# A second buffer for the split rows of an expert pass, chosen by a register, with the turn two passes ahead and the split in a pass's second step

## The chip, the core and the metric

The kernel runs on one core of one Trainium2 chip. The metric is the time of one execution in device microseconds, taken as the median of several runs. Engines are named as in the profile: PE is TensorE, with its weight loads apart as PEld; DVE is VectorE, ACT is ScalarE, POOL is GpSimd, SP is SyncE. Each engine has a sequencer that works through its program; PEldq, ACTq, DVEq and SPq are rows of these sequencers.

## What is computed

Two layers in a row over 4096 tokens (2 sequences of 2048) of 256 features: relative-position attention with 16 heads, then a mixture of 8 experts, of which each token uses two. Each is followed by a layer norm over a residual. The change touches the experts alone:

```python
probs = softmax(einsum('bsd,ed->bse', x, router_w)); token_probs, probs_idx = top_k(probs, 2)
gates = sum(token_probs[..., None] * one_hot(probs_idx, 8), axis=-2)
# for each of the 8 experts, with its gate g:
y = gelu(einsum('bsd,fd->bsf', x, wgw) + wgb)          # 1024 hidden units
h = y * (einsum('bsd,fd->bsf', x, w1w) + w1b)
out = einsum('bsf,df->bsd', h, w2w) + w2b
acc = acc + out * g[..., None]
```

## The kernel before, in words

Five stages follow each other, each a block in which every engine has its own program and all engines meet at the end: projections, attention, norm with router logits, routing, experts (`stage_experts`), combining. The routing stage sorts the tokens by expert into `scratch_xs` and leaves in `bounds` and `starts` how many passes each expert has and at which row each pass begins.

**A pass** (`blk`) takes 256 rows of one expert, or 128 in an expert's last one or two passes: 29 passes of 256 rows and 10 of 128 here (39 in all). `blocks` runs them as two register loops for each expert, one for the passes of 256 rows and one for those of 128; ahead of them each engine reads the expert's three bounds from memory into registers (`span` and `blocks`, lines 1261, 1262, 1268).

Every fp32 value is held as a sum of two fp16 halves, so each product is three fp16 matmuls (`HALVES`). In a pass, with f = 0 to 7 over eight groups of 128 hidden units:

- PE `gate_up(f)` (L1326) makes the gate and the up product, 12 matmuls with the rows' halves `xh` as the moving operand. I call it gate f.
- ACT takes the GELU of the gate into `act_out` (L1379); DVE multiplies with the up product into `hid` (L1453); ACT writes the high half of `hid` to `hh` (L1384), DVE the low half (L1458). The f-th of these stands on ACT after the GELU of f+1.
- PE `down_product(f)` (L1338) multiplies `hh` with the third weight into `ye_ps`, 6 matmuls (3 in a pass of 128 rows). It stands two steps behind the gate. I call it down f.
- For the next pass PE `turn_x` (L1315) transposes the loaded rows `xin` into PSUM `xe_ps`; ACT `turned_high` (L1366) writes the high half of `xh`, DVE `turned_low` (L1427) the low half.
- DVE adds the bias into `yout` (L1464), SP stores it and loads `xin` for a later pass (`move`).

The end of a pass before the change reads, on PE: gate 7, down 5, `turn_x(blk + 1)`, down 6, down 7. ACT's pass ends with the high halves 6 and 7 and `turned_high(blk + 1)`; DVE's with the low halves 6 and 7, `turned_low(blk + 1)` and `yout`. There is one `xh`, so the next pass's gate 0 waits for `x_low` of its own rows, and `turned_high` may only write when PE has read the old rows for gate 7:

```python
def gate_up(blk, f, par, rows):
    if f == 0:
        pe.wait_ge(x_low, blk + 2)
```

POOL splits the weights of the next expert in the meantime. The order on every engine is the order of the code. All waits are on semaphores, most on a count worked out from the register `blk`.

Of the kernel before, what the change touches and what calls it, by code (L numbers as in the profile page):

```python
# [62 lines left out]
def constants():  # L63

    half = DK // 2
    expo = np.arange(0, DK, 2, dtype=np.float32) / np.float32(DK)
    freq = (np.float32(1.0) / np.power(np.float32(10000.0), expo).astype(np.float32)).astype(np.float64)
    tok = np.arange(S, dtype=np.float64)
    rot = np.zeros((P, 4, S), np.float32)
    for r in range(P):  # L70
        d = r % DK
        w = freq[d % half]
        for k, base in ((0, 0.0), (2, float(S))):
            ang = (tok + base) * w
            own = -np.cos(ang) if d < half else np.cos(ang)
            rot[r, k] = own
            rot[r, k + 1] = np.sin(ang)
    ang = tok[None, :] * freq[:, None]
    p = np.concatenate([np.sin(ang), np.cos(ang)], 0)
    hi = p.astype(np.float16)  # L80
    lo = (p - hi.astype(np.float64)).astype(np.float16)
    pk = np.stack([hi, lo])
    r, s = np.meshgrid(np.arange(P), np.arange(P), indexing="ij")
    gt, lt, eq = ((np.where(m, 0.0, NEG)) for m in (r > s, r < s, r == s))
    mask = np.concatenate([gt, lt, eq], 1).astype(np.float32)
    ident = np.eye(P, dtype=np.float32)
    before = (r < s).astype(np.float32)
    order = np.tile(np.arange(E, 0, -1, dtype=np.float32), (P, NT))
    count = np.tile(np.repeat(np.arange(NBLK + 2, dtype=np.float32), E), (P, 1))
    return {"c_rot": rot, "c_pk": pk, "c_mask": mask, "c_ident": ident, "c_before": before, "c_order": order,  # L90
            "c_count": count}
# [936 lines left out]
def stage_route(nc, d, g, w, x1, logits, gates, slots, bounds, starts):  # L1028
# [5 lines left out]
    with ExitStack() as ctx:  # L1034
# [26 lines left out]
        count = sb("count", [P, NBLK + 2, E], F32)  # L1061
        late = sb("late", [P, NBLK + 2, E], F32)
        lates = sb("lates", [P, NBLK + 2], F32)
# [38 lines left out]
        def _(dve):  # L1102
# [82 lines left out]
            table = [P, NBLK + 2, E]  # L1185
# [26 lines left out]
def stage_experts(nc, d, g, w, bounds, starts):  # L1212
# [4 lines left out]
    with ExitStack() as ctx:  # L1217
# [14 lines left out]
        xh = sb("xh", [P, 2, CT, BLK], F16)  # L1232
# [42 lines left out]
        def _(sp):  # L1275
# [7 lines left out]
            def move(blk, rows):  # L1283
                sp.wait_ge(x_turned, blk + 2)
                load_x(first_row(blk + 2))
                own_row = first_row(blk, UNITS - 2)
                sp.wait_ge(y_ready, blk + 1 + 1)
                sp.dma_start(g["ys"][bass.ds(own_row, rows)].rearrange("(i p) n -> p i n", p=P), yout[:, 0:rows // P, :]
                             ).then_inc(y_out, 16)
# [7 lines left out]
            load_x(BLK)  # L1297
            with sp.Fori(0, E // 2) as pair:
                for par in range(2):
                    blocks(sp, pair * 2 + par, move)  # L1300
# [3 lines left out]
            sp.wait_ge(x_in, total * 16 + 32)  # L1304
# [3 lines left out]
        def _(pe):  # L1308
# [9 lines left out]
            def gate_up(blk, f, par, rows):  # L1318
                if f == 0:
                    pe.wait_ge(x_low, blk + 2)  # L1320
                pe.wait_ge(hidden, blk * FT + f + 1)
                for n in range(2):
                    for ct in range(CT):
                        for k, (wp, xp) in enumerate(HALVES):
                            at = ct * F + f * P
                            last = nc.tensor.matmul(gu[:, f % 4, n, 0:rows], wh[:, par, n, wp, at:at + P],  # L1326
                                                    xh[:, xp, ct, 0:rows],
# [17 lines left out]
            turn_x(0)  # L1345
            with pe.Fori(0, E // 2) as pair:
                for par in range(2):
# [3 lines left out]
                    def multiply(blk, rows):  # L1351
# [4 lines left out]
                        turn_x(blk + 1)  # L1356
# [6 lines left out]
        def _(act):  # L1363
            def turned_high(blk):
                act.wait_ge(x_turned, blk + 1)
                nc.scalar.activation(xh[:, 0], x_ps[:, :, :], ACT.Copy).then_inc(x_high, 1)  # L1366

            def expert(e, par, load):
# [6 lines left out]
                def gate(blk, rows):  # L1375
# [10 lines left out]
                    turned_high(blk + 1)  # L1386
# [37 lines left out]
        def _(dve):  # L1424
            def turned_low(blk):
                dve.wait_ge(x_high, blk + 1)
                nc.vector.tensor_tensor(xh[:, 1], x_ps[:, :, :], xh[:, 0], ALU.subtract).then_inc(x_low, 1)  # L1427
# [14 lines left out]
            with dve.Fori(0, E // 2) as pair:  # L1442
                for par in range(2):
# [5 lines left out]
                    def multiply(blk, rows):  # L1449
# [10 lines left out]
                        turned_low(blk + 1)  # L1460
# [92 lines left out]
def build(nc, d, out):  # L1553
    g = scratch(nc)
    with ExitStack() as ctx:
# [8 lines left out]
        starts = sb("starts", [P, NBLK + 2], I32)  # L1564
# [66 lines left out]
```

## Time and profile before

| | |
|---|---|
| median of 3 runs | 2852.05 us (2848.91 to 2854.41) |
| profiled execution, its time | 2851.87 us |
| profiled execution, its span | 2850.1 us |
| expert stage, first gate to last pass's end | 2113.5 to 2752.5 us of the span |
| PE busy / DVE / ACT / POOL, whole span | 85% / 71% / 51% / 35% |

The span is the time from the first to the last instruction in the trace; the 1.8 us between it and the execution's time lie around it. The trace gives for each instruction its start, its duration and what ended the idle time ahead of it.

### The profile page before, as it was taken

How to read it: one execution, taken by the hardware profiler on the slowest of the kernel's cores; microseconds unless marked ns; L12 is line 12 of the kernel's file. 1: busy time of each engine (PE TensorE's matmuls, PEld its weight loads, DVE VectorE, ACT ScalarE, POOL GpSimd, SP SyncE). 2: the span in 40 equal slices, each digit the busy share in tenths (PEclk: the TensorE clock that was granted, in tenths of full speed). 3: DMA queues.
4: the chain of work that ended last, by engine and by line, in shares of the span. 5: the costliest groups of instructions: out<-in, count | busy, mean ns of one | idle time of the engine just before them, and what ended most of it. 6: DMA issues, size and time to landing. Idle time of an engine off the chain costs nothing. (4 is left out here: it accounts for less than half of the span.)

```text
span 2850.1 us, 59083 instructions
## 1 busy us (share of the span) xinstructions
PE 2430.3 (85%) x18056; PEld 1262.1 (44%) x18057; DVE 2023.0 (71%) x4426; ACT 1463.7 (51%) x1957; POOL 1001.3 (35%) x1280
## 2 busy tenths in 40 slices
PE   5839999999999999999999999977038999999950
PEld 2403433433433433334333333336027777877740
DVE  4549998998998998998998999815324444444446
ACT  3403666666766666666666666652014444433320
POOL 6613432423423424324233233241662421233026
PEclk9857999999999999999999999988569999999985
DMA  8996011111111111111111010012332221120024
GB/s 221 230 154 229 21 42 36 29 34 36 34 35 29 35 34 29 35 38 36 27 38 37 24 38 22 1 37 87 111 120 71 79 71 58 50 72 28 31 61 141
DMA packets 167814, 180.64 MB, mean 63 GB/s; under 512 B 26392, under 2 KB 150296, under 8 KB 167448
## 3 DMA queue, kind: packets, MB, share of 16 engines
q1 hardware_dynamic: 140360, 116.04, 16.2%
q10 hardware_dynamic: 16896, 29.63, 3.5%
q0 software_dynamic: 10320, 31.99, 3.2%
q8 instruction: 126, 2.06, 0.3%
q14 instruction: 112, 0.92, 0.1%
HBM read 115.32 MB, written 61.87 MB: 62 GB/s over the span
## 5 line engine op out<-in xcount | busy, mean ns | idle before, releaser
L765 DVE TENSOR_REDUCE part<-mx_ps 128x1 f32<-128x512 f32 (+1 forms) x2048 | 1240.9, 651 | 132.5 <-PE mx_ps L538 105.6
L709 ACT ACTIVATE prob<-sc_ps 128x1024 f32<-128x1024 f32 x1024 | 992.4, 1021 | 465.8 <-PE sc_ps L563 275.9
L538 PE MATMUL mx_ps<-kmax,qop 96*128 96x512 f16 (+3 forms) x2400 | 712.0, 350 | 51.3 <-DMA qop<-scratch_qs 46.8
L575 PE MATMUL acc<-prob,vals 128*32 128x512 f32 x4096 | 547.0, 606 | 5.9 <-POOL prob L835 5.9
L538 PEld LDWEIGHTS mx_ps<-kmax,qop 96*128 96x128 f16 x2400 | 210.4, 98 | 594.4 <-DVE part L765 330.5
L807 POOL TENSOR_SCALAR_AFFINE_SELECT prob<-prob 128x256 f32<-128x256 f32 x256 | 103.8, 406 | 1010.2 <-ACT prob L709 1010.2
L1326 PE MATMUL gu<-xh,half 128*128 128x256 f16 (+1 forms) x3744 | 408.4, 264 | 23.0 <-issue 19.2
L1326 PEld LDWEIGHTS gu<-xh,half 128*128 128x128 f16 x3744 | 333.7, 99 | 69.5 <-issue 30.3
L563 PE MATMUL sc_ps<-qop,kexp 97*128 97x512 f16 (+3 forms) x1280 | 360.4, 347 | 3.9 <-ACT joint L709 0.8
L1453 DVE SCALAR_TENSOR_TENSOR hid<-gu,bcur,act_out 128x256 f32<-128x256 f32 (+1 forms) x312 | 140.3, 450 | 312.4 <-ACT act_out L1379 311.2
L560 PE MATMUL sc_ps<-qop,kexp 97*128 97x512 f16 (+3 forms) x1152 | 328.3, 348 | 3.4 <-ACT prob L709 2.9
L1379 ACT ACTIVATE act_out<-gu,bcur 128x256 f32<-128x256 f32 (+1 forms) x312 | 139.2, 446 | 356.9 <-PE gu L1326 355.8
L769 DVE CUSTOM_DVE_ANT_0 masked<-mx_ps,mask 128x384 f32<-128x384 f32 x512 | 281.5, 550 | 22.8 <-PE mx_ps L543 22.7
L1338 PE MATMUL ye_ps<-half,hh 128*128 128x256 f16 x1632 | 226.2, 273 | 28.1 <-DVE hh L1458 27.2
L709 ACT ACTIVATE joint<-sc_ps 128x1024 f32<-128x1024 f32 x128 | 124.6, 1021 | 165.0 <-PE sc_ps L568 164.1
L835 POOL TENSOR_TENSOR prob<-prob,joint 128x256 f32<-128x256 f32 x256 | 185.2, 724 | 21.3
L1338 PEld LDWEIGHTS ye_ps<-half,hh 128*128 128x128 f16 x1632 | 147.7, 98 | 71.4 <-DVE hh L1458 32.5
L1409 POOL CAST half<-raw 128x256 f16<-128x256 f32 x168 | 58.2, 400 | 340.4 <-PE ye_ps L1338 331.1
L543 PE MATMUL mx_ps<-kmax,qop 96*128 96x128 f16 x1536 | 175.3, 224 | 2.0
L543 PEld LDWEIGHTS mx_ps<-kmax,qop 96*128 96x128 f16 x1536 | 112.5, 99 | 139.9 <-DVE part L765 117.2
L807 POOL TENSOR_SCALAR_AFFINE_SELECT joint<-joint 128x1024 f32<-128x1024 f32 x128 | 137.3, 1094 | 68.1 <-ACT joint L709 67.6
L575 PEld LDWEIGHTS acc<-prob,vals 128*32 128x32 f32 x4096 | 80.8, 108 | 155.2 <-issue 137.5
(151 smaller groups left out, 2022.5 us busy)
## 6 DMA issues: line engine op xcount, KB each, us to landing
qop<-scratch_qs SPq DMA_DIRECT2D x480, 64.0 KB, 2.3
raw<-in_w ACTq DMA_DIRECT2D x16, 1024.0 KB, 10.0
scratch_xs<-zero POOLq DMA_DIRECT2D x23, 512.0 KB, 13.1
xin<-scratch_xs SPq DMA_DIRECT2D x41, 256.0 KB, 2.7
scratch_qs<-stg SPq DMA_DIRECT2D x16, 512.0 KB, 6.4
scratch_vs<-vst SPq DMA_DIRECT2D x32, 256.0 KB, 7.0
raw<-in_wg ACTq DMA_DIRECT2D x8, 1024.0 KB, 5.3
scratch_ys<-yout SPq DMA_DIRECT2D x29, 256.0 KB, 2.1
```

The costliest lines, as they stand in the source:

```text
L538: last = nc.tensor.matmul(bank[:, col:col + width], q(cls), kmax[0:NSPLIT, h, run[0] * P:run[0] * P + width], start=True, stop=True, skip_ ...
L543: last = nc.tensor.matmul(bank[:, n * P:(n + 1) * P], q(cls), kmax[0:NSPLIT, h, T * P:(T + 1) * P], start=(n == 0), stop=(n == 2), skip_gr ...
L560: last = nc.tensor.matmul(out[:, 0:split], k(t), q(HIGH, 0, split), start=True, stop=True, skip_group_check=True)
L563: last = nc.tensor.matmul(out[:, split:CH], k(t), q(LOW, split, CH), start=True, stop=True, skip_group_check=True)
L575: last = nc.tensor.matmul(acc[32 * h:32 * h + 32, :], vals[:, key_block(c, step), h, :], prob[:, (2 * step + h // 2) % NP, h % 2, :], star ...
L709: nc.scalar.activation(into, sc_ps[:, pair, :, :], ACT.Exp, scale=SCALE).then_inc(exped, 1)
L765: nc.vector.reduce_max(into, mx_ps[:, pos % NM, 0:width], AX).then_inc(slot_free, 1)
L769: nc.vector.tensor_tensor_reduce(out=masked[:, :], in0=mx_ps[:, pos % NM, 0:3 * P], in1=mask[:, :], scale=1.0, scalar=2 * NEG, op0=ALU.add ...
L807: return nc.gpsimd.affine_select(out=tile, in_=tile, pattern=blocks + [[-sign, P]], compare_op=op, fill=0.0, base=0, channel_multiplier=sign)
L835: nc.gpsimd.tensor_tensor(into, into, high[:, pair, :, cols], ALU.add).then_inc(joined, 1)
L1326: last = nc.tensor.matmul(gu[:, f % 4, n, 0:rows], wh[:, par, n, wp, at:at + P], xh[:, xp, ct, 0:rows], start=(ct == 0 and k == 0), stop=( ...
L1338: last = nc.tensor.matmul(y_ps[:, i, :], hh[:, f, hp, i * P:(i + 1) * P], wh[:, par, 2, wp, f * C:(f + 1) * C], start=(f == 0 and i == 0 a ...
```

## The change

`xh` gets a second buffer (2 KB more in each partition). The buffer of pass `blk` is `blk % 2`, worked out in registers, so ACT's and DVE's split and all 96 gate and up matmuls of a pass address `xh` through a register. With two buffers, PE turns the rows of pass `blk + 2` at the end of pass `blk` (and of passes 0 and 1 ahead of the loops), SP loads a pass further ahead, and ACT and DVE split the rows of pass `blk + 1` in the second step (f = 1) of pass `blk`. The table `starts` gets one more entry.

```diff
-        xh = sb("xh", [P, 2, CT, BLK], F16)
+        xh = sb("xh", [P, 2, 2, CT, BLK], F16)
...
             def move(blk, rows):
-                sp.wait_ge(x_turned, blk + 2)
-                load_x(first_row(blk + 2))
+                sp.wait_ge(x_turned, blk + 3)
+                load_x(first_row(blk + 3))
...
             load_x(BLK)
+            sp.wait_ge(x_turned, 2)
+            load_x(first_row(2))
...
+                buf = blk % 2
                 pe.wait_ge(hidden, blk * FT + f + 1)
...
-                                                    xh[:, xp, ct, 0:rows],
+                                                    xh[:, bass.ds(buf, 1), xp, ct, 0:rows].rearrange("p a n -> p (a n)"),
...
             turn_x(0)
+            turn_x(1)
...
-                        turn_x(blk + 1)
+                        turn_x(blk + 2)
...
-                nc.scalar.activation(xh[:, 0], x_ps[:, :, :], ACT.Copy).then_inc(x_high, 1)
+                nc.scalar.activation(xh[:, bass.ds(blk % 2, 1), 0].rearrange("p a c n -> p (a c) n"), x_ps[:, :, :], ACT.Copy
+                                     ).then_inc(x_high, 1)
...
-                    turned_high(blk + 1)
+                        if f == 1:
+                            turned_high(blk + 1)
...
-                nc.vector.tensor_tensor(xh[:, 1], x_ps[:, :, :], xh[:, 0], ALU.subtract).then_inc(x_low, 1)
+                buf = lambda half: xh[:, bass.ds(blk % 2, 1), half].rearrange("p a c n -> p (a c) n")
+                nc.vector.tensor_tensor(buf(1), x_ps[:, :, :], buf(0), ALU.subtract).then_inc(x_low, 1)
...
-                        turned_low(blk + 1)
+                            if f == 1:
+                                turned_low(blk + 1)
```

[...]

PE, start of a pass of 256 rows, before the change:

```order
L1269 ISA
L1321 ISA
L1326 MATMUL gu<-xh,half 128x256 x12
L1321 REGISTER_ALU
L1326 MATMUL gu<-xh,half 128x256 x12
```

The same place in the changed kernel:

```order
L1269 ISA
L1324 ISA
L1329 ISA
L1329 MATMUL gu<-xh,half 128x256
L1329 ISA
L1329 MATMUL gu<-xh,half 128x256 x2
L1329 ISA
L1329 MATMUL gu<-xh,half 128x256
L1329 ISA
L1329 MATMUL gu<-xh,half 128x256 x8
L1324 REGISTER_ALU
```

Four register instructions are added, one ahead of gate 0's first matmul and three between its first five; they leave the four addresses of `xh` in registers, which the other gates of the pass use without further register work.

PE, entry into the experts (from the first transposes to the first bound that is read), as a difference:

```order
-L1307 UNCONDITIONAL_BRANCH
-L1315 MATMUL xe_ps<-idente,xin 128x128 x4
-L1346 UNCONDITIONAL_BRANCH
-L1346 ISA
+L1309 UNCONDITIONAL_BRANCH
+L1317 MATMUL xe_ps<-idente,xin 128x128 x8
+L1350 UNCONDITIONAL_BRANCH
+L1350 ISA
 L1261 ISA
 L1261 TENSOR_LOAD bounds
```

The transposes of pass 1 now stand ahead of the loop's entry and of the reading of the bounds.

ACT, first steps of a pass of 256 rows in the changed kernel (before, the rows of L1370 stood as one row of L1366 behind the pass's last `hh`):

```order
L1384 ACTIVATE act_out<-gu,bcur 128x256
L1384 ACTIVATE act_out<-gu,bcur 128x256
L1389 ACTIVATE hh<-hid 128x256
L1370 ISA
L1370 ACTIVATE xh<-xe_ps 128x512
L1384 ACTIVATE act_out<-gu,bcur 128x256
L1389 ACTIVATE hh<-hid 128x256
```

The split's high half stands between the high half of `hid` 0 and the GELU of gate 2; DVE's low half stands at the same place, between its low half 0 and its product 2.

## Rows read from the trace of the kernel before

**Rows 1.** The page: each engine's busy us, share and instructions.

```profile
PE 2430.3 (85%) x18056; PEld 1262.1 (44%) x18057; DVE 2023.0 (71%) x4426; ACT 1463.7 (51%) x1957; POOL 1001.3 (35%) x1280
```

**Rows 2.** Busy us (x instructions) by engine, then granted clock: expert stage.

```profile
2113.50:2752.50 639.00, 589.23 (x5532) 499.13 (x5532) 301.42 (x710) 261.94 (x673) 164.65 (x312) 0.98 0.17 59
```

**Rows 3.** Groups by line and form, expert stage: count, busy us, mean ns, idle.

```profile
L1326 PE MATMUL gu<-xh,half 128*128 128x256 f16 x2784 | 344.9, 279 | 22.1 <-issue 19.2 <-DVE xh L1427 2.9
L1326 PE MATMUL gu<-xh,half 128*128 128x128 f16 x960 | 63.5, 219 | 0.9 <-DVE xh L1427 0.9
L1366 ACT ACTIVATE xh<-xe_ps 128x512 f16<-128x512 f32 x39 | 22.6, 578 | 0.0
```

**Rows 4.** Timeline (start us, us, engine) where one 256-row pass follows another.

```profile
2148.89 1.21 PEld L1338 LDWEIGHTS ye_ps<-half,hh 128*128 128x128 f16 x12 [0.56 <-DVE hh L1458]
2148.99 0.43 DVE L1458 TENSOR_TENSOR hh<-hid,hh 128x256 f16<-128x256 f32 x1 [0.15 <-ACT hh L1384]
...
2149.47 0.69 DVE L1427 TENSOR_TENSOR xh<-xe_ps,xh 128x512 f16<-128x512 f32 x1
2150.29 3.83 PEld L1326 LDWEIGHTS gu<-xh,half 128*128 128x128 f16 x36 [0.20 <-issue]
```

**Rows 5.** Timeline where one 128-row pass follows another.

```profile
2177.14 0.22 PEld L1338 LDWEIGHTS ye_ps<-half,hh 128*128 128x128 f16 x3 [0.24 <-DVE hh L1458]
...
2177.28 0.69 DVE L1427 TENSOR_TENSOR xh<-xe_ps,xh 128x512 f16<-128x512 f32 x1 [0.19 <-ACT xh L1366]
2177.90 0.42 DVE L1464 TENSOR_TENSOR yout<-ye_ps,b 128x256 f32<-128x256 f32 x1
2178.10 2.01 PEld L1326 LDWEIGHTS gu<-xh,half 128*128 128x128 f16 x36 [0.73 <-issue]
```

**Rows 6.** PE's sequencer on the loop's line at the boundary of rows 4 (ns).

```profile
L1269 PEldq COMPARE_BRANCH  x1: 218/218/218, 2149.6 to 2149.6; - x1
L1269 PEldq FUSED_REGOPS  x1: 41/41/41, 2149.9 to 2149.9; - x1
```

**Rows 7.** Sequencer rows ahead of a gate at an expert's start (gate's load 2258.00).

```profile
L1268 PEldq FUSED_REGOPS  x2: 51/101/151, 2257.0 to 2257.4; - x2
L1269 PEldq FUSED_REGOPS  x1: 41/41/41, 2257.8 to 2257.8; - x1
2258.00 5.20 PEld L1326 LDWEIGHTS gu<-xh,half 128*128 128x128 f16 x36 [3.25 <-issue]
```

**Rows 8.** Timeline and PE's last register row at the entry into the experts.

```profile
2109.49 0.72 PEld L1315 LDWEIGHTS xe_ps<-idente,xin 128*128 128x128 f32 x4 [109.70 <-DMA b<-in_b]
2110.64 0.38 SPq L1280 DMA_DIRECT2D xin<-scratch_xs  x1
...
2112.74 0.68 DVE L1427 TENSOR_TENSOR xh<-xe_ps,xh 128x512 f16<-128x512 f32 x1
...
2113.55 5.73 PEld L1326 LDWEIGHTS gu<-xh,half 128*128 128x128 f16 x36 [3.33 <-issue]
...
L1269 PEldq FUSED_REGOPS  x1: 46/46/46, 2112.5 to 2112.5; - x1
```

**Rows 9.** Timeline of steps 1 to 3 of a 128-row pass.

```profile
2180.32 0.37 ACT L1379 ACTIVATE act_out<-gu,bcur 128x128 f32<-128x128 f32 x1
...
2180.72 0.35 DVE L1453 SCALAR_TENSOR_TENSOR hid<-gu,bcur,act_out 128x128 f32<-128x128 f32 x1
...
2180.99 0.28 DVE L1458 TENSOR_TENSOR hh<-hid,hh 128x128 f16<-128x128 f32 x1
...
2181.69 0.26 PEld L1338 LDWEIGHTS ye_ps<-half,hh 128*128 128x128 f16 x3
...
2182.95 0.22 PEld L1338 LDWEIGHTS ye_ps<-half,hh 128*128 128x128 f16 x3 [0.22 <-DVE hh L1458]
```

**Rows 10.** Timeline of steps 1 to 3 of a 256-row pass.

```profile
2155.34 0.42 DVE L1458 TENSOR_TENSOR hh<-hid,hh 128x256 f16<-128x256 f32 x1
...
2156.45 0.64 PEld L1338 LDWEIGHTS ye_ps<-half,hh 128*128 128x128 f16 x6
```

More of the change, by code:

```diff
@@ L88, in constants @@
     order = np.tile(np.arange(E, 0, -1, dtype=np.float32), (P, NT))
-    count = np.tile(np.repeat(np.arange(NBLK + 2, dtype=np.float32), E), (P, 1))
+    count = np.tile(np.repeat(np.arange(NBLK + 3, dtype=np.float32), E), (P, 1))
     return {"c_rot": rot, "c_pk": pk, "c_mask": mask, "c_ident": ident, "c_before": before, "c_order": order,
@@ L1060, in stage_route @@
         upto = sb("upto", [P, 2, 2, E], F32)
-        count = sb("count", [P, NBLK + 2, E], F32)
-        late = sb("late", [P, NBLK + 2, E], F32)
-        lates = sb("lates", [P, NBLK + 2], F32)
+        count = sb("count", [P, NBLK + 3, E], F32)
+        late = sb("late", [P, NBLK + 3, E], F32)
+        lates = sb("lates", [P, NBLK + 3], F32)
         r_ps = ctx.enter_context(nc.psum_tensor("r_ps", [P, 2, NT * E], F32))
@@ L1183, in _ @@
             aside(V.tensor_copy(bounds[:, 2 * E:3 * E], whole[:, :]))
-            table = [P, NBLK + 2, E]
+            table = [P, NBLK + 3, E]
             aside(V.tensor_tensor(tails[:, :], upto[:, u, 1], whole[:, :], ALU.subtract))
@@ L1303, in _ @@
             sp.sem_inc(passed, 1)
-            sp.wait_ge(x_in, total * 16 + 32)
+            sp.wait_ge(x_in, total * 16 + 48)
             sp.sem_inc(passed, 1)
@@ L1563, in build @@
         bounds = sb("bounds", [P, 3 * E], I32)
-        starts = sb("starts", [P, NBLK + 2], I32)
+        starts = sb("starts", [P, NBLK + 3], I32)
         with ExitStack() as inner:
```

## The prediction

> **What bounds the kernel now.** I read the page first: PE is busy 85% of the span, the highest share [rows 1], so a gain has to take idle time from PE. Next the expert stage alone, the only one whose order changes: PE is busy 589.2 of 639.0 us at a granted clock of 0.98 [rows 2]. Its 49.8 us of idle time are all that could be won. Groups by line and form say where it is: ahead of gate and up products 23.0 us, of which 19.2 in "issue" (PE waited for nothing the profile shows) and 3.8 for the split, at few places [rows 3]. So only the timeline shows what the split of the rows costs: how long the next gate 0 waits for it.
>
> After a pass of 256 rows, the low half of `xh` ends at 2149.47 + 0.69 = 2150.16 and gate 0's first weight load starts 0.13 later, at 2150.29 [rows 4]. After a pass of 128 rows it is the same: 2177.28 + 0.69 = 2177.97, and 2178.10 [rows 5]. So the split does set gate 0, but down 6 and 7 cover most of it. A pair of weight load and matmul over 256 columns takes 0.109 us (the 36 of gates 0 to 2 span 3.83, [rows 4]); the 12 weight loads of down end at 2150.10, so their last starts near 2150.00, and gate 0 could start at 2150.11 instead of 2150.29: 0.18 lost. After a 128-row pass (3 pairs from 2177.14) it could start at 2177.47: 0.63 lost. Most of the 0.20 and 0.73 that the rows call "issue" is this wait.
>
> **The change part by part.**
>
> *Gate 0 no longer waits for the split.* 29 passes of 256 rows are each followed by a pass of the same expert, and 2 of 128 rows are. At most 29 x 0.18 + 2 x 0.63 = 6.5 us come back. At the 8 ends of experts nothing does: gate 0 stands 3.25 us behind with PE idle while the sequencer reads the bounds [rows 7], long after the split.
>
> *But the sequencer is late next.* It blocks at down 7's wait and starts on the loop's end only when that is released: low half 7 ends at 2149.42 [rows 4], the branch starts at 2149.6 and takes 0.218, the loop's register instruction starts at 2149.9 [rows 6]. Register instructions there start 0.1 apart: 2257.8, then the one of gate 0's wait, then the weight load at 2258.00 [rows 7]. So at rows 4's place follow the wait at 2149.95, the added address instruction at 2150.05 and gate 0 at 2150.15 to 2150.25: 0.04 to 0.14 earlier than now, I take 0.10. Times 29: **-2.9 us** (0 to -5.2). The three further register instructions among gate 0's first five matmuls need 0.3 us; four pairs over 256 columns last 0.44 and cover them, four pairs over 128 columns (36 in 2.01, 0.056 each, [rows 5]) last 0.22 and don't. For the 10 passes of 128 rows I take 0.1 lost on those 0.3, against 0.1 to 0.2 gained at the 2 boundaries between two of them: **+0.6 us** (-0.6 to +2).
>
> *At an expert's start* the first address instruction adds 0.1 to a chain that nothing covers, 7 times: **+0.8 us** (an instruction with comparisons takes 0.151, [rows 7], so up to 1.4).
>
> *Entry into the experts.* Now PE turns pass 0 at 2109.49, then its sequencer works through the loop's entry and the bounds, the last register instruction at 2112.5, 3.0 us later, while ACT and DVE split; gate 0 starts at 2113.55, 0.13 after the low half [rows 8]. Changed, the transposes of pass 1 stand ahead of all that, and they wait for the low half of pass 0 (x_low, to 2113.42), since `xe_ps` is single. Their rows are loaded from 2110.64, after the first turn, with 2.8 us to land. So the second turn starts at 2113.55, and gate 0 follows 3.0 + 0.1 + 0.1 + 0.1 later at 2116.9: **+3.3 us**, once. What hid the reading of the bounds was the split; that cover is gone. More if the load lands later; the clock has nothing to lose, gate 0 to 2 already run at the lower level there (5.73 us against 3.83).
>
> *The split in step 1.* ACT's copy takes 0.578 [rows 3], DVE's subtraction 0.69 [rows 4]; both now stand between the chains of f = 0 and f = 1 or 2. Pass of 256 rows: low half 1 ends at 2155.76, down 1 starts only at 2156.45 [rows 10]: 0.69 of slack. ACT is free again before gate 2 is done; DVE's `hid` 2, and low half 1 behind it, come about 0.3 later. Nothing on PE. Pass of 128 rows: the GELU of gate 2 (2180.32) waits for ACT's copy, to about 2180.7; DVE's subtraction runs to 2181.4; `hid` 2 moves from 2180.72 to 2181.37, low half 1 from 2180.99 to 2181.64, its end to 2181.92, so down 1 starts at 2181.98 instead of 2181.69 [rows 9], 0.29 late. But down 2 waits 0.22 for its low half already [rows 9], a chain that starts at gate 3, ahead of down 1: most of the 0.29 falls into that wait. **+0.5 us** over 10 passes (up to +2.9 if none is absorbed). While POOL splits weights DVE's low halves take longer; for those 8 passes **+0.4 us** (0 to 2.4, 0.3 each).
>
> *The tails.* ACT and DVE lose 1.27 us of work there, all behind down 7 or beside it; `yout` starts within 0.1 of the subtraction's end in the short pass [rows 5], but down 7 itself is hardly earlier. 0. SP's added register row is behind a wait: 0.
>
> *The 3744 gate and up matmuls take their address from a register.* No PE row of before does so. Lower bound: 0. `yout` reads its bias through a register on DVE and starts 0.07 before its predecessor's end [rows 5], so there the register costs no dispatch time that shows; and matmul streams with register waits run at 0.056 a pair. Upper bound: if each such matmul had to be worked through by the sequencer as its own register instructions are, a pair costs 0.1 us (the spacing in [rows 7]), or 0.15 (the longest). I take **0**: the address stands ready in a register, and nothing in the trace shows a dispatch path for single matmuls. It is the weakest choice here, and I keep both ends.
>
> Sum: -2.9 + 0.6 + 0.8 + 3.3 + 0.5 + 0.4 = +2.7 us. The profiled execution took 2851.87 us, 0.2 under the median of 2852.05; so 2854.6, and I say **2854.7 us** against the median. 0.2% (5.7 us) is about what a measurement can tell from no change; this is within it.
>
> **The rivals.**
>
> *A. Forecast: the wait goes, branch and entry take its place; 2850 to 2858.* Chance 0.55. For it: every term above has a row.
>
> *B. Register-held matmuls go through PE's sequencer, about 0.1 us each.* Over 256 columns the pair's 0.109 hides it; over 128 columns a pair grows from 0.056 to 0.1: 960 x 0.044 = 42 us, less some 0.1 us a step of waits for low halves that the slower gates fill (8 steps, 10 passes: 8 to 12 us). +30 and the rest of A: 2885 us. This is the one on the other side; it decides from a price above 0.056 us and shows from about 0.07. For it: the sequencer's instructions do start 0.1 apart. Against: static matmuls clearly don't pay it. Chance 0.27.
> On this the Trainium skill ("TensorE: Matmul & The Clock Gate", section on 56 ns instead of 53.3) says that a warm pair of 128 columns starts every 55.6 ns with hardware decoding, and that the sequencer's microcode needs about 62 ns a matmul without it. The trace agrees with the first number (2.01 us for 36). If a register address sent a matmul down that path, an estimate from that page is 960 x 6 ns = 6 us, about 2860.
>
> *C. The same at 0.15 us or more.* The 256-row passes pay too: 2784 x 0.041 + 960 x 0.094 = 204 us, some 3050 us; at 0.12 about 2935. Nothing speaks for it but that its price is unknown. Chance 0.14.
>
> *D. The waits go at no cost to the sequencer* (address instructions run ahead of PE): -6.5 + 3.3 + 0.4 = -2.8, so 2849. Against: rows 6 show the sequencer starting only after down 7's release. Even this is under 0.2%. Chance 0.04.
>
> **How the numbers follow.** The time is A's. The range takes A and D whole and B up to 0.103 us a pair: 2849 to 2890, leaving out C and a little of B, 0.18 in all. A's own range is 2850 to 2858; about 0.06 of its chance is above 2857.8, 0.01 below 2846. Same: 0.48 from A, 0.04 from D, 0.02 from B. Slower: 0.06 + 0.25 + 0.14 = 0.45. Faster: 0.01 from A.
>
> **What will show it.** The distance from low half 7's end to gate 0's weight load after 256 rows: now 0.87; A says about 0.77, D 0.69. The mean time of 36 weight loads in 128-row passes: 2.01 with A (plus 0.1 to 0.3 in gate 0), over 3.5 with B; in 256-row passes 3.83 with A and B, over 4.2 with C. Gate 0 of the stage 3.3 us later than now. Down 1 of a 128-row pass about 0.3 late, down 2 not. Wrong would be the whole if register addresses cost time on PE; wrong in small if the second load of `xin` lands late or the split in step 1 delays down 2 as well.

## The result, and the profile after

| | median us | runs | lowest to highest |
|---|---|---|---|
| before | 2849.79 | 6 | 2844.32 to 2854.41 |
| changed | 2862.67 | 6 | 2856.29 to 2868.26 |

The ratio is 1.0042 with a 95% interval of 1.0025 to 1.0059: slower by 0.42%; the medians differ by 12.9 us. The forecast was 2854.7 us, 2.7 slower and within 0.2%. The range (2849 to 2890) held the time, but by luck: its part above 2858 was room for rival B, which did not happen, and the likeliest case A alone, 2850 to 2858, did not hold it. The profiled execution is the slowest of the six (2868.26 us), and that of before ran 2851.87, so the two traces lie 16.4 us apart, more than the medians.

Page and expert stage of the changed kernel: each engine's busy us, and then the same stretch as in [rows 2], from the stage's first gate on (us, busy us with count of PE, PEld, DVE, ACT, POOL, granted clock, DMA share, GB/s).

```profile
PE 2434.1 (85%) x18060; PEld 1264.0 (44%) x18061; DVE 2023.8 (71%) x4426; ACT 1462.2 (51%) x1957; POOL 999.7 (35%) x1280
2116.79:2755.80 639.01, 586.82 (x5402) 494.49 (x5402) 296.25 (x690) 254.65 (x655) 160.40 (x306) 0.97 0.16 56
```

Shares and clock say almost nothing: PE does the same work, and the same 639 us hold slightly less of it than in [rows 2]. The groups answer to [rows 3]; with a register in its address a matmul's form no longer shows its columns, so the two sizes stand in one row.

```profile
L1329 PE MATMUL gu<-xh,half 128*128 x3654 | 410.3, 267 | 23.4 <-issue 23.4
```

PE no longer waits for DVE's `xh` ahead of a gate (2.9 and 0.9 in [rows 3]). The wait has gone, as the change says, but "issue" has grown from 19.2 to 23.4, so PE idles as long ahead of these products as before (23.0). What came instead is only seen place by place. I took the start of gate 0's first weight load of each of the 39 passes from both traces; the distance from one to the next is what a pass costs. In the kernel before, the passes of each of the first three groups below that end alike have the same length to 0.05 us, in the changed one to 0.15; "alike" leaves apart the passes ahead of an expert with an odd number (12.8 before) and with an even one (13.2). The first pass of an expert varies by more: POOL splits weights there, and the granted clock is at the lower of its two levels for a varying time (mean 0.88 to 1.00 over four such passes of the kernel before).

| passes (count), each from gate 0 to the next gate 0 | before | changed |
|---|---|---|
| 256 rows, not the first of its expert (21) | 17.10 | 17.04 |
| 128 rows, then one of 128 rows (2) | 10.71 | 10.88 |
| 128 rows, then the next expert (7), their sum | 90.90 | 95.41 |
| first of experts 1 to 7 (7), their sum | 136.11 | 138.98 |
| pass 0 | 19.64 | 25.84 |
| first turn to first gate 0, once | 4.06 | 7.70 |

The rest of the program doesn't take part: ahead of the first turn and behind the last pass's gate 0 the two profiles are equally long to 0.5 us.

Timeline where one 256-row pass follows another (start us, us, engine), which answers to [rows 4], and PE's sequencer there (ns), which answers to [rows 6]:

```profile
2158.35 1.21 PEld L1341 LDWEIGHTS ye_ps<-half,hh 128*128 128x128 f16 x12 [0.56 <-DVE hh L1465]
...
2158.45 0.43 DVE L1465 TENSOR_TENSOR hh<-hid,hh 128x256 f16<-128x256 f32 x1
...
2159.67 3.86 PEld L1329 LDWEIGHTS gu<-xh,half 128*128 128x128 f16 x36
...
L1269 PEldq COMPARE_BRANCH  x1: 229/229/229, 2159.0 to 2159.0; - x1
L1324 PEldq FUSED_REGOPS  x1: 42/42/42, 2159.4 to 2159.4; - x1
L1329 PEldq FUSED_REGOPS  x4: 46/52/96, 2159.5 to 2160.0; - x4
```

Low half 7 ends at 2158.88 and gate 0 follows 0.79 later, against 0.87 before. The chain is the one forecast: branch, wait, address instruction, weight load. The 36 loads take 3.86 instead of 3.83.

Steps 1 to 3 of a 128-row pass, which answer to [rows 9] (gate 0 at 2187.59, its 36 loads in one row), with DVE's sequencer:

```profile
2187.59 2.18 PEld L1329 LDWEIGHTS gu<-xh,half 128*128 128x128 f16 x36 [0.50 <-issue]
...
2189.78 0.59 ACT L1370 ACTIVATE xh<-xe_ps 128x512 f32 x1
...
2190.66 0.69 DVE L1434 TENSOR_TENSOR xh<-xe_ps,xh 128x512 f32 x1 [0.40 <-ACT xh L1370]
...
2191.53 0.28 DVE L1465 TENSOR_TENSOR hh<-hid,hh 128x128 f16<-128x128 f32 x1
...
2191.86 0.22 PEld L1341 LDWEIGHTS ye_ps<-half,hh 128*128 128x128 f16 x3 [0.47 <-DVE hh L1465]
...
2192.82 0.26 PEld L1341 LDWEIGHTS ye_ps<-half,hh 128*128 128x128 f16 x3
...
L1434 DVEq FUSED_REGOPS  x2: 46/91/136, 2190.4 to 2190.6; - x2
```

ACT's copy ends at 2190.37, DVE's subtraction starts 0.29 later: two register instructions of 0.14 and 0.05 stand behind its wait, where before the gap was 0.03 [rows 4, 5]. Down 1 starts 4.27 after gate 0; before it was 3.59 (2178.10 to 2181.69, [rows 5, 9]). Of this 0.68, 0.16 is gate 0's own (2.18 for 36 loads against 2.01), and 0.52 is the late subtraction. Down 2 then doesn't wait at all where before it waited 0.22 [rows 9]: it starts 5.23 after gate 0 instead of 4.85, 0.38 later. Without gate 0's own 0.16, 0.22 stays.

The entry and pass 0, which answer to [rows 8]:

```profile
2109.07 3.60 DVE L1438 COPY bcur<-ball 128x16 f32<-128x16 f32 x1 [87.53 <-DMA b<-in_b]
2109.09 0.72 PEld L1317 LDWEIGHTS xe_ps<-idente,xin 128*128 128x128 f32 x4 [109.47 <-DMA b<-in_b]
...
2112.58 0.68 DVE L1434 TENSOR_TENSOR xh<-xe_ps,xh 128x512 f16<-128x512 f32 x1
2112.73 15.06 POOL L1420 TENSOR_TENSOR half<-raw,half 128x256 f16<-128x256 f32 x24
...
2113.38 0.71 PEld L1317 LDWEIGHTS xe_ps<-idente,xin 128*128 128x128 f32 x4 [3.57 <-DMA xin<-scratch_xs]
...
2116.79 6.17 PEld L1329 LDWEIGHTS gu<-xh,half 128*128 128x128 f16 x36 [2.70 <-issue]
...
2122.48 0.49 DVE L1460 SCALAR_TENSOR_TENSOR hid<-gu,bcur,act_out 128x256 f32<-128x256 f32 x1 [1.91 <-ACT act_out L1384]
...
2122.88 5.19 DVE L1465 TENSOR_TENSOR hh<-hid,hh 128x256 f16<-128x256 f32 x1
...
2128.20 0.77 PEld L1341 LDWEIGHTS ye_ps<-half,hh 128*128 128x128 f16 x6 [5.24 <-issue]
```

The second turn starts at 2113.38 and gate 0 3.4 behind it. Then comes what no term had at this size: DVE's low half 0 takes 5.19 us instead of 0.42. It ends at 2128.07, 0.28 after POOL's 24 subtractions on the weights have ended (2127.79), and down 0 waits with it.

At an expert's start (answers to [rows 7]) an address instruction of 0.101 stands ahead of the weight load, with three more behind it:

```profile
2269.21 6.75 PEld L1329 LDWEIGHTS gu<-xh,half 128*128 128x128 f16 x36 [3.44 <-issue]
L1329 PEldq FUSED_REGOPS  x4: 46/49/101, 2269.1 to 2269.5; - x4
```

From the last low half (2265.20 to 2265.49) gate 0 is 3.72 away, against 3.53 before; at six of the seven starts the difference is 0.16 to 0.21.

### The profile page after: what moved, and what is told of

Read it like the earlier page. It is cut to its first block and busy times, and to the rows that moved or that the text cites. A ratio compares the mean times of both kernels' runs of the same rounds, so it can differ in the third digit from the quotient of the medians.

```text
span 2866.3 us, 59410 instructions
## 1 busy us (share of the span) xinstructions
PE 2434.1 (85%) x18060; PEld 1264.0 (44%) x18061; DVE 2023.8 (71%) x4426; ACT 1462.2 (51%) x1957; POOL 999.7 (35%) x1280
## 5 line engine op out<-in xcount | busy, mean ns | idle before, releaser
L1329 PE MATMUL gu<-xh,half 128*128 x3744 | 416.1, 266 | 23.4 <-issue 23.4
L825 POOL TENSOR_TENSOR joint<-joint 128x1024 f32<-128x1024 f32 x64 | 149.5, 2357 | 0.0
## 6 DMA issues: line engine op xcount, KB each, us to landing
scratch_xs<-zero POOLq DMA_DIRECT2D x23, 512.0 KB, 13.2
```

## The experiments

Each was timed in turns with the kernel before on the same chip. There were three such chips, one for `again`, `registers_only` and the two `pool_late` kernels, one for `static_pe`, `address_ahead`, `entry_loads` and `high_first`, one for the rest; kernels of different groups are compared by their ratios. "Stage" below is the time from the first gate 0 to that of the last pass in its profile (before: 627.2).

### Does it repeat, and what is pass 0 worth?

`again` is the changed kernel once more.

> The changed kernel as it stands, once more. Its first profile shows 16.2 us more span than before: 3.2 at the entry into the experts, 6.2 in pass 0 (where one low half on DVE takes 5.19 us while POOL splits weights), 2.9 in the first passes of the other experts, 4.5 from the 128-row passes that end an expert, 0.4 between two of those, less 1.4 at the 256-row boundaries. Theory 1 (pass 0's stall is an accident of the phase between DVE and POOL): this profile has no low half over 1.1 us in pass 0 in this execution, or one of another length, and the time is 7 to 13 us over before. Theory 2 (the stall belongs to the changed order): a low half of about 5.2 us stands in pass 0 again, and the time is 12 to 16 us over before.

Measured: 2861.3 us, ratio 1.0051 (1.0038 to 1.0063), as the second theory had it. Pass 0 took 24.06; 256 rows 17.04, 128 rows 10.89 (10.88 in the first trace). DVE's row in pass 0:

```profile
2119.60 4.67 DVE L1465 TENSOR_TENSOR hh<-hid,hh 128x256 f16<-128x256 f32 x1
```

`pool_late_after` and `pool_late_before` put one wait ahead of POOL's first weight split, in the changed kernel and in the one before:

```diff
+            pool.wait_ge(down, 16)
             with pool.Fori(0, E // 2 - 1) as pair:
```

> The changed kernel with POOL's first split of weights held back until pass 0 is done (one wait added; the later splits are unchanged). If DVE's low halves are held up by POOL's split, pass 0 has none over 0.5 us and pass 0 is 5 to 6 us shorter than in the first profile of the changed kernel; the time falls by 5 us if that stall is in every execution, by 1 to 3 if it is in some. If the stall comes from something else (the clock, the register address), it stays.

> The kernel before with the same wait ahead of POOL's first split. Its pass 0 has two low halves of 0.9 us, each 0.5 over an undisturbed one, of which PE waits 0.25. Expected: within 1 us of before, whichever theory holds, since before has no long stall in pass 0. It gives the effect of the wait by itself, for the comparison with the changed kernel that has it.

Measured: 2859.52 us, 1.0035 (1.0022 to 1.0048), and 2849.55 us, 1.0004 (0.9995 to 1.0013). DVE's low half 0 in pass 0, and the bias copy at the entry, in `pool_late_after`:

```profile
2111.61 0.18 DVE L1439 COPY bcur<-ball 128x16 f32<-128x16 f32 x1 [88.23 <-DMA b<-in_b]
...
2124.50 0.41 DVE L1466 TENSOR_TENSOR hh<-hid,hh 128x256 f16<-128x256 f32 x1
```

Without POOL beside it the low half takes 0.41 and the copy 0.18 instead of 3.60; pass 0 falls to 18.80. So POOL's work is the cause of the 5.19, and that is shown. Its price in the total is less clear. By the profiles, pass 0 is 7.0 and 5.3 shorter, and the passes that now lie beside POOL take 17.61 and 17.37 instead of 17.04 (+0.9): 6.1 and 4.4 us net. The medians of `again` and `pool_late_after` differ by 1.8 us only, their ratios by 0.0016 (4.6 us), and the intervals of the two ratios overlap. So I take about 5 us from the profiles as an estimate; that every execution loses as much is not shown. In the kernel before the order of events misses the stall: in its profile, and in those of its variants with POOL's first split at the same place, pass 0 took 18.6 to 20.5.

The Trainium skill (SBUF — State Buffer, "Who interferes with whom") states that the port pair shared by VectorE and GpSimd is an exclusive lock. A VectorE instruction with two inputs in SBUF contends for it with a GpSimd instruction that reads SBUF, and so does a copy in a mode with two ports; other instructions with at most one SBUF input do not. The trace of the changed kernel agrees in which instruction suffers: the subtraction of `hid` and `hh` took 5.19, the one that reads PSUM and `xh` 0.68 (2112.58) and the product that reads `gu` 0.49 (2122.48), all beside POOL's splitting.

### The registers alone

`registers_only` has the order of before and one split at the tail, but the two buffers and their register addresses. In part, against the changed kernel:

```diff
-                        turn_x(blk + 2)
+                        turn_x(blk + 1)
...
-                        if f == 1:
-                            turned_high(blk + 1)
+                    turned_high(blk + 1)
...
```

> The order of before (turn one pass ahead, split at the end of a pass), but two buffers of split rows chosen by a register, for all 3744 gate and up matmuls and both halves of the split. If a register address costs a matmul nothing and only the added register instructions count: gate 0 starts 0.1 later after every wait for the split and 0.15 more go in gate 0 of the 128-row passes, so 39 x 0.1 to 0.25 + 10 x 0.15 = 5 to 11 us over before. If the cost were in each matmul, 128-row gates would take over 0.7 us for 12 pairs instead of 0.67, 10 us or more in all on top. If registers cost nothing: within 1 us of before.

Measured: 2864.11 us, 1.0055 (1.0042 to 1.0068), stage 642.7: 15.4 us over the kernel before, where 5 to 11 were expected. The addresses alone cost as much as the whole change, but elsewhere: a pass of 256 rows takes 17.55 instead of 17.10, and 17.04 in the changed kernel, so that the two times are close is a coincidence. ACT's copy in the kernel before at the place of [rows 4], and then the boundary here with the sequencers of DVE and PE:

```profile
2148.86 0.58 ACT L1366 ACTIVATE xh<-xe_ps 128x512 f16<-128x512 f32 x1
...
2146.27 0.58 ACT L1367 ACTIVATE xh<-xe_ps 128x512 f32 x1
...
2147.15 0.69 DVE L1430 TENSOR_TENSOR xh<-xe_ps,xh 128x512 f32 x1 [0.33 <-ACT xh L1367]
...
2148.13 3.86 PEld L1327 LDWEIGHTS gu<-xh,half 128*128 128x128 f16 x36 [0.63 <-issue]
L1430 DVEq FUSED_REGOPS  x2: 46/94/143, 2146.9 to 2147.1; - x2
L1327 PEldq FUSED_REGOPS  x4: 46/52/96, 2148.0 to 2148.5; - x4
```

High half to low half is 0.30 instead of 0.03, low half to gate 0 0.29 instead of 0.13 [rows 4]: together 0.43 of the 0.45. Each is a register instruction that stands behind a wait and ahead of the instruction that everybody waits for. The move of the split in the full change takes both out of this chain again for 256 rows.

`regs_only_ahead` has ACT and DVE work out the parity before they wait (DVE's part):

```diff
             def turned_low(blk):
+                dve.reg_mov(reg, blk % 2)
+                odd = dve.snap(reg, min_val=0, max_val=1)
                 dve.wait_ge(x_high, blk + 1)
-                buf = lambda half: xh[:, bass.ds(blk % 2, 1), half].rearrange("p a c n -> p (a c) n")
+                buf = lambda half: xh[:, bass.ds(odd, 1), half].rearrange("p a c n -> p (a c) n")
```

> As registers_only (2864.1 us; order of before, two buffers chosen by a register), but ACT and DVE work out the parity ahead of their wait. In registers_only a pass of 256 rows takes 17.55 where before takes 17.10; by its trace 0.27 of this lies between high and low half (two register instructions behind DVE's wait) and 0.16 between low half and gate 0 (PE's). Theory: high half to low half falls from 0.30 to 0.18, the pass to 17.43, and with it 29 x 0.12 + 10 x 0.12 = 4.7 us: about 2859.5, ratio 1.0037. Rival (the 0.45 comes from somewhere else, such as the copy or the buffers' place): 17.55 stays, 2864.

Measured: 2861.56 us, 1.0040 (1.0027 to 1.0054), passes of 256 rows 17.44.

```profile
2226.20 0.59 ACT L1371 ACTIVATE xh<-xe_ps 128x512 f32 x1
...
2226.97 0.69 DVE L1438 TENSOR_TENSOR xh<-xe_ps,xh 128x512 f32 x1 [0.22 <-ACT xh L1371]
L1438 DVEq FUSED_REGOPS  x1: 104/104/104, 2226.8 to 2226.8; - x1
```

One instruction of 0.10 is left behind the wait, the gap is 0.18, and the pass of 256 rows is 0.11 shorter, as the theory had it. Its other part missed: the two passes of 128 rows ahead of another stay at 11.3, and the sum of the seven ahead of an expert at 93.3. The intervals of the two ratios again overlap, and the pass lengths decide.

`address_ahead` is the same edit on `pool_late_after`.

> As pool_late_after (2859.5 us), but ACT and DVE work out the parity of the pass in a register ahead of their wait for the turned rows and for the high half, so one short register instruction (0.05) stands behind the wait instead of two (0.17 and 0.05). If DVE's late subtraction is what holds down 1 and down 2 in passes of 128 rows (0.54 and 0.24 late now), the distance from the high half's end to the low half's start falls from 0.29 to about 0.13, down 1 comes 0.1 to 0.2 earlier, and the ten passes of 128 rows give 1 to 2 us: 2858. Passes of 256 rows stay at 17.04. Rival (the lateness comes from ACT's copy standing ahead of the GELU of gate 2, not from the register work): nothing changes, 2859.5, within 0.5.

Measured: 2854.42 us, 1.0022 (1.0011 to 1.0033). Gap 0.18 instead of 0.30, down 1 4.15 after gate 0 instead of 4.27; the sum of the seven 128-row passes ahead of an expert 94.24 instead of 94.99. The stage doesn't show it (629.9 against 629.5, the first passes of the experts vary by more), and the intervals of the two ratios overlap, so the 5 us between the two medians, taken on two chips, say nothing on the edit. What shows its effect is the shorter distances.

### PE without register addresses

`static_pe`: gate and up products read a fixed third buffer. It holds the constant 0.5, so this kernel leaves out the products of the real rows; waits and order stay. It has the wait of `pool_late_after` too.

```diff
-                                                    xh[:, bass.ds(buf, 1), xp, ct, 0:rows].rearrange("p a n -> p (a n)"),
+                                                    xh[:, 2, xp, ct, 0:rows],
```

> The changed kernel with POOL's first split held until pass 0 has ended (as in pool_late_after, 2859.5 us), and PE's gate and up products read a third, fixed buffer instead of the one chosen by a register; that buffer holds the constant 0.5, so the products are of constants, not of the rows. All waits, the two buffers of ACT and DVE and their address instructions stay. Theory 1 (only the four address instructions of gate 0 cost, about 0.1 us each where nothing covers them): a pass of 256 rows 0.05 to 0.12 shorter than the 17.04 of the changed kernel, one of 128 rows followed by another 10.88 -> about 10.7, gate 0 of each later expert about 0.1 to 0.2 earlier, together 4 to 7 us: about 2854 us, ratio to before 1.001 to 1.003. Rival (register-held addresses also cost each matmul something): 36 weight loads in gates 1 to 7 get shorter too, and it falls by more than 8 us, below 2851. Second rival (the cost is on ACT's and DVE's side or in the order): under 2 us, above 2857.

Measured: 2854.78 us, 1.0017 (1.0008 to 1.0027), stage 627.0. The loads of gates 0 to 2 in a pass of 256 rows, in one of 128 rows after one of 256, and in one of 128 rows after another of 128:

```profile
2229.18 3.92 PEld L1328 LDWEIGHTS gu<-xh,half 128*128 128x128 f16 x36
...
2246.20 2.10 PEld L1328 LDWEIGHTS gu<-xh,half 128*128 128x128 f16 x36
...
2179.54 2.01 PEld L1328 LDWEIGHTS gu<-xh,half 128*128 128x128 f16 x36 [0.34 <-issue]
```

In the two passes of 128 rows ahead of which PE idles, the 36 loads take 2.01 again, so there the 2.18 was the register instructions. In the other eight they take 2.10 or 2.11, against 2.17 to 2.20 with registers: the register instructions are 0.07 to 0.10 of it. The other 0.09 is not theirs. In gates 1 and 2 of such a pass 12 loads span 0.614 with register addresses and without: 0.056 a pair. A register-held address costs a matmul nothing; rivals B and C are out. The Trainium skill (TensorE: Matmul & The Clock Gate, "Wait — 56ns, not 53.3ns?") gives 55.6 ns from one warm back-to-back matmul of 128 columns to the next, and about 62 ns a matmul where the sequencer's microcode has to handle it. The trace agrees with the first for both kinds of address, and the 62 ns path isn't taken. That the prediction's estimate by that path, about 2860, came near the time is chance.

With 256 rows gate 0 starts 0.695 after low half 7, right behind down 7's loads, and yet the pass is 17.01, only 0.09 shorter than before. The 36 loads take 3.92 instead of 3.83: after idle time PE took the first loads of a gate closer together here (12 loads of gate 0 in 128 rows span 0.576, and 0.667 without idle time ahead). This is the 0.09 of the eight passes too. So the 0.18 that the prediction called lost after 256 rows was 0.09.

The seven 128-row passes ahead of an expert sum to 93.13 in `static_pe`, 94.99 in `pool_late_after` and 90.90 before. So PE's registers are 0.27 of each (0.18 at the expert's start, where gate 0 is back at 3.52, the rest in the pass's own gate 0). The other 0.32 is the early split with 0.22 to 0.30 and, in the five of the seven ahead of which PE no longer idles, the 0.09 of gate 0's loads.

### The entry

`entry_loads` brings the rows of pass 1 into `yout` at once, so that the second turn waits for no load.

```diff
             load_x(0)
+            load_x(BLK, yout, x_in1)
...
-            load_x(BLK)
-            sp.wait_ge(x_turned, 2)
             load_x(first_row(2))
...
-            turn_x(1)
+            turn_x(1, rows=yout, done=x_in1, count=16)
```

> As pool_late_after (2859.5 us), but the rows of pass 1 are loaded at the stage's start into yout's buffer, which is free then, and turned from there, so the second turn waits for no load, only for the low half of pass 0. Theory: the second turn starts about 1.3 us after the first turn's end (split: 0.6 and 0.7) and gate 0 about 3.4 us behind it, since the sequencer's work at the loop's entry stays where it is; gate 0 comes 1.0 to 2.0 us earlier than in the changed kernel, 7.5 us after the first turn at most becomes 5.9 to 6.3: 2858 us. Rival (the sequencer's 3.4 us has other things to wait for, such as the bounds): no change of gate 0's distance from the first turn. What would be against both: the entry falls back to the 4.1 us of before.

Measured: 2856.22 us, 1.0028 (1.0015 to 1.0042).

```profile
2104.28 0.71 PEld L1317 LDWEIGHTS xe_ps<-idente,xin 128*128 128x128 f32 x4 [110.74 <-DMA b<-in_b]
...
2106.87 0.72 PEld L1317 LDWEIGHTS xe_ps<-idente,yout 128*128 128x128 f32 x4 [1.88 <-issue]
...
2110.31 0.77 PEld L1329 LDWEIGHTS gu<-xh,half 128*128 128x128 f16 x5 [2.73 <-issue]
```

First turn to gate 0 is 6.03, against 7.37 in `pool_late_after`: the load held the second turn for 1.3. The sequencer's 3.4 behind the second turn stays. The six profiles of before's order other than the first show 3.20 to 3.85, five of them at most 3.36; the 4.06 of [rows 8] had DVE's bias copy beside POOL in it, at 3.35 us. In the kernel before, the low half of the split starts only at 2112.74 [rows 8], when that copy ends:

```profile
2109.47 3.35 DVE L1431 COPY bcur<-ball 128x16 f32<-128x16 f32 x1 [87.77 <-DMA b<-in_b]
```

So the entry costs about 4.3 us, not the 3.3 of the forecast, which one pair of profiles seems to confirm (2113.55 to 2116.79).

### What the wait was worth, on the kernel before

`high_first` keeps one buffer and lets gate 0 start on the high half.

```diff
-                    pe.wait_ge(x_low, blk + 2)
+                    pe.wait_ge(x_high, blk + 1)
...
+                    if f == 0 and n == 0:
+                        terms = sorted(terms, key=lambda t: t[2])
+                    for k, (ct, wp, xp) in enumerate(terms):
+                        if f == 0 and n == 0 and xp == 1 and terms[k - 1][2] == 0:
+                            pe.wait_ge(x_low, blk + 2)
...
```

> The kernel before with one edit: gate 0's products of the high half of the rows stand first and wait for x_high alone; the wait for the low half stands behind these eight. One buffer, no register address, order otherwise as before. Theory (the wait for the split is worth at most 0.1 us a pass of 256 rows since the sequencer's branch stands behind it): gate 0 after 256 rows starts 0.78 us after low half 7 instead of 0.88, 29 times, and 0.3 to 0.5 earlier at the two boundaries between passes of 128 rows: -3 us, about 2846, ratio 0.999. Rival (the weight loads of down are still queued, or the second wait costs as much again): no change, ratio 1.0000 within 0.0005.

Measured: 2844.95 us, 0.9986 (0.9976 to 0.9996), stage 624.2. Faster than both kernels, though by 0.14% only.

```profile
2222.25 0.43 DVE L1462 TENSOR_TENSOR hh<-hid,hh 128x256 f16<-128x256 f32 x1
...
2222.73 0.69 DVE L1431 TENSOR_TENSOR xh<-xe_ps,xh 128x512 f16<-128x512 f32 x1
2223.37 3.92 PEld L1330 LDWEIGHTS gu<-xh,half 128*128 128x128 f16 x36
...
2227.21 0.41 DVE L1462 TENSOR_TENSOR hh<-hid,hh 128x256 f16<-128x256 f32 x1
...
2227.67 0.55 PEld L1342 LDWEIGHTS ye_ps<-half,hh 128*128 128x128 f16 x6 [0.39 <-DVE hh L1462]
```

Gate 0 starts while the low half is still being written, 0.69 behind low half 7 as in `static_pe`. A pass of 256 rows takes 16.94, the two of 128 rows ahead of another 10.35 and 10.32 (10.71 before). Of the 0.16, 0.09 is the wait. The other 0.07 is at down 0, which follows its low half by 0.05 instead of 0.12; in this order its second wait's register instruction has left its place behind the release. The same place in the kernel before:

```profile
2231.42 0.41 DVE L1458 TENSOR_TENSOR hh<-hid,hh 128x256 f16<-128x256 f32 x1
...
2231.95 0.33 PEld L1338 LDWEIGHTS ye_ps<-half,hh 128*128 128x128 f16 x4 [0.45 <-issue]
```

`y_ready_first` tried to win that 0.07 alone:

```diff
-                pe.wait_ge(h_low, blk * FT + f + 1)
                 if f == 0:
                     pe.wait_ge(y_ready, blk + 1)
+                pe.wait_ge(h_low, blk * FT + f + 1)
```

> The kernel before with down 0's two waits exchanged: y_ready stands ahead of h_low, so the register instruction that works out y_ready's threshold runs while PE waits for low half 0 anyway, not after its release. In high_first a pass of 256 rows fell from 17.10 to 16.94, of which by its trace 0.09 lies at gate 0 and 0.07 at down 0, where that instruction is gone. Theory: 17.03, the same in all 39 passes, -2.7 us: 2846.8, ratio 0.9990. Rival (the 0.07 was gate 0's order too): 17.10, 2849.5.

Measured: 2847.78 us, 0.9998 (0.9989 to 1.0007), 256 rows 17.10. The edit missed:

```profile
2232.89 0.42 DVE L1458 TENSOR_TENSOR hh<-hid,hh 128x256 f16<-128x256 f32 x1
...
2233.42 0.56 PEld L1338 LDWEIGHTS ye_ps<-half,hh 128*128 128x128 f16 x6 [0.45 <-issue]
...
L1335 PEldq EVENT_SEMAPHORE  x1: 51/51/51, 2233.3 to 2233.3; - x1
```

Still one instruction, now an EVENT_SEMAPHORE of 0.05 that waits for `h_low`, stands between the release and the weight load. Of two waits the compiler put the decisive one on the instruction ahead, whatever their order in the source. That the 0.07 is this instruction is read from the traces, not isolated by a run.

`high_first_one_bound` adds to `high_first` that PE keeps an expert's end as the start of the next, every second time:

```diff
-                    blocks(pe, pair * 2 + par, multiply)
+                    hi = blocks(pe, pair * 2 + par, multiply, lo=hi if par else None)
...
```

> high_first (2845.0 us), and for every second expert PE keeps the end of the expert before in its register as the start of this one, instead of reading it again. One read with its checks takes 0.81 us in PE's sequencer at an expert's start, where nothing covers it; 4 of the 7 later experts save one. Theory: gate 0 of these experts 0.8 earlier, -3.2 us, 2841.7, ratio 0.9972. Rival (the expert's start is then set by something else, such as ACT's or DVE's own reads): the gates after it wait instead and it stays at 2845.

Measured: 2843.53 us, 0.9977 (0.9968 to 0.9986), the lowest median of all. The passes ahead of experts 1, 3, 5 and 7 fall from 12.85, 12.84, 12.82 and 12.96 to 12.11, 12.10, 12.08 and 12.07, 3.1 us in all. The stage of the profile is 3.4 shorter than in `high_first` (620.8). The medians differ by 1.4 us and the ratios by 0.0009 (2.6 us) with overlapping intervals, so how much the time gained is not settled. Within the stage the first passes moved both ways:

```profile
2188.82 3.29 DVE L1466 TENSOR_TENSOR hh<-hid,hh 128x256 f16<-128x256 f32 x1
...
2192.16 0.98 PEld L1346 LDWEIGHTS ye_ps<-half,hh 128*128 128x128 f16 x6 [3.26 <-DVE hh L1466]
```

The first pass of expert 1 takes 22.90 instead of 19.60: again DVE was held until 0.27 after the end of POOL's casts. Others are shorter, and with pass 0 the eight sum to 156.5 against 156.7. An earlier gate 0 meets POOL at another place.

`trimmed` is the changed kernel with every repair: `pool_late_after`, `address_ahead`, `entry_loads`, the exchanged waits and the kept bound.

> The changed kernel with all that the runs found: POOL's first split after pass 0, parity ahead of the waits on ACT and DVE, pass 1's rows loaded at once at the entry, y_ready waited for ahead of h_low, and every second expert's start kept in a register. From 2859.5: -1.4 (address), -1.3 (entry), -2.7 (y_ready), -3.2 (bounds): 2851, ratio 1.0005, so the changed order, with all repairs, is no better than the unrepaired kernel before. Rival (the repairs overlap the stalls of the early split, or the order has more to give once they are gone): under 2846.

Measured: 2855.71 us, 1.0026 (1.0016 to 1.0036), stage 627.9. 2851 was expected; the exchanged waits, 2.7 of it, give nothing, so 2853.6 was to be had at best. Even with all these repairs, one of which also helps the kernel before, the changed order is slower than the kernel before. Its entry is 6.28 against 3.2, and a 256-row pass 17.04.

## Why the prediction was wrong in size

*The wait goes, the sequencer takes its place*: the mechanism held. Gate 0 after 256 rows came 0.79 behind low half 7, forecast 0.77. But the step "0.18 lost" was wrong: 0.09 is all there was (`static_pe`, `high_first`), and register instructions in gate 0 took 0.03 of it back. Measured -0.06 a pass, -1.3 us over the 21 passes that can be compared and -1.8 if all 29 behave alike; forecast -2.9; the end of the range, -5.2, was not there to be had.

*Passes of 128 rows*, the term "+0.6": gate 0's 36 loads take 2.17 to 2.20 instead of 2.01, 1.7 us over 10 passes. The register instructions are 0.07 to 0.10 of it in eight passes and 0.16 in two, about as priced with 0.1; the 0.09 of loads without idle time ahead was not in the term. At the two boundaries between passes of 128 rows PE idles for 0.50 instead of 0.73, so 0.5 us come back: 1.2 us in all.

*The split in step 1*, the term "+0.5": down 1 is 0.52 late, not 0.29. I had priced DVE's addressing at nothing; 0.26 of instructions stand behind its wait (`registers_only`, `regs_only_ahead`). The step "most of the 0.29 falls into that wait" was right in kind: down 2 is only 0.22 late beyond gate 0's own 0.16, so that 0.22 stays in each of 10 passes: 2.2 us.

*An expert's start*, the term "+0.8": 0.18 each and not 0.1, 1.3 us.

*The entry*, "+3.3": about 4.3. Gate 0 was forecast 7.4 behind the first turn and came 7.0 to 7.7 behind it in the five profiles with this entry; what was off is the base. The 4.06 of the profiled execution held a bias copy stretched to 3.35, where six other profiles of before's order show 3.20 to 3.85. Without the long copy it is the second load, 1.3 later than the split needs, that the second turn waits for.

*POOL beside DVE*, "+0.4 (0 to 2.4)": the largest miss. I priced it as 0.3 on each low half and 2.4 at most, while the trace of before held this row, which I passed over:

```profile
2194.68 2.52 DVE L1458 TENSOR_TENSOR hh<-hid,hh 128x256 f16<-128x256 f32 x1
```

Pass 0 was 4.4 and 6.2 longer than before in the two profiles of the changed kernel. The lower granted clock of that pass (0.87 and 0.84 against 0.90) is in these numbers and is not taken apart from the stall. The stall's share of the medians is only estimated, as said at `pool_late_after`.

*Register-held matmuls at nothing*: right, and rivals B and C fell for the right reason. D (the wait goes at no cost) fell at its size: even without PE's registers (`static_pe`) 256-row passes gain 0.09 only.

With the measured terms: -1.8 + 1.7 - 0.5 + 2.2 + 1.3 + 4.3 = 7.2 us, and pass 0's estimated 5 make 12.2; measured 12.9 and, in `again`, 12.6 above the kernel before on its chip (2848.67). The sum rests on profiles of single executions and leaves the experts' first passes out, whose sum was 136.1 in the profile of before and 139.0 and 133.4 in the two of the changed kernel; how much of the difference lies there stays open. Of the 10 us that the likeliest case A was short, the POOL term is an estimated 4.6, the split 1.7, the gain after 256 rows 1.1 and the entry 1.0.

## What to carry to other kernels

A register address was free on the matmul here and dear ahead of it: count the register instructions that stand between a wait and the instruction that it releases, on every engine that takes the address, since each lengthened the chain by 0.07 to 0.18 us here, in every pass. Before buying a second buffer, ask whether the first products need all of the operand; here reordering eight products gave back the wait without a register. Where PE idles only briefly before a group, read the gain from the length of the whole period, not from the start of the first weight load.

## What the runs showed of the hardware

- A DVE subtraction with both inputs in SBUF can be held by back-to-back POOL instructions for as long as these last: 5.19, 4.67 and 3.29 us for an instruction of 0.41. POOL's instructions start 0.35 (casts) or 0.63 (subtractions) apart, so it was held over many of them, and each time it ended 0.27 or 0.28 after the last of that kind.
- Whether it is held depends on when it meets POOL: in the trace of before 52 of 53 low halves beside POOL took 0.41 to 1.00, one 2.52. Over all profiles the first passes of experts 1 to 6 took 19.1 to 22.9 us; the granted clock differs between them too.
- The register instructions of an address took 0.14 and 0.05 on DVE, and 0.10 and three times about 0.05 on PE; with the parity worked out ahead, the one left on DVE took 0.10. A read of a bound with its range check took 0.8 us of PE's sequencer, and without it the pass ahead of four experts was 0.78 shorter on average (`high_first_one_bound`).
- After the idle 0.2 us of [rows 4] PE's next 36 loads took 3.83, without idle time 3.92: half of it was made up by itself.
